# Audio tower kernel: the expert units' gate turns placed four rounds behind their first products, their second products two units behind

## The chip, the cores and the metric

One core of one Trainium2 chip. The metric is the device time of one execution in microseconds (us); lower is better. The kernel is written by hand: each engine has its own instruction stream, and semaphores order the streams.

## The reference

A batch of 16 audio signals goes through three layers, with 750 positions of width 192 each:

```python
power = |rfft(frames * window)|**2;  h = log(power @ mel + 1e-6) @ dct @ w_proj + b_proj
n = layernorm(h)                                   # attention, 12 heads of 16
q, k, v = n @ V_Q @ U_Q + bq, n @ V_K @ U_K + bk, n @ V_V @ U_V + bv
h = h + softmax((q @ M_U) @ (M_V @ k.T) / 4) @ v
n = layernorm(h)                                   # 8 routed experts and a shared one
w, idx = gate(n)                                   # 2 experts of 8 for each position
h = h + sum_k w[k] * expert[idx[k]](n) + shared(n)
# expert: a = (n @ W1 + B1) * (n @ W3 + B3); glu(a) @ W2 + B2
```

## The kernel before

After a front part (spectrum and first layer of all signals), the kernel runs a loop over 16 batches b (one signal each) with three **sections** g = 0, 1, 2 (four heads each). A section has 24 **rounds** k. A round issues an A tile (scores whose row maxima VectorE takes, L1235, for a later section), a B tile (scores that ScalarE turns into exponentials, L1022), and in every second round from 6 on a half of the values' product. `schedule` builds the list of tiles of a section, `net_tiles` gives it the tiles of the feed-forward layer of the batch before, and every engine walks the same list in the same order. Tile number p writes PSUM slot p % 3, so TensorE may write it only when the reader of tile p - 3 is done (`slot_read`, `tile_read`).

The feed-forward layer of a batch has 13 **units** of up to two tiles of 125 or 128 rows: u = 0 to 2 for the shared expert, u = SH + r with r = 0 to 9 for the routed rows, which lie sorted by expert. A unit goes through these steps:

- **X(t, .)**: TensorE turns the unit's rows (L1745), ScalarE copies them (`copy_rowsT`, L1038).
- **H(u)**: ten first products on TensorE (lines with wAh, wAl, wBh, wBl), ScalarE copies them out (`copy_h1`, L1044). In the next round VectorE multiplies and clips (`swiglu`, L1390 to L1393), ScalarE takes the tanh (L1065), and in the round after that VectorE forms the gate product (`gate_product`, L1401, L1403).
- **G(u)**: TensorE turns the gates (`turn_gates`, L1776), ScalarE copies them (`copy_ggT`, L1060). G waits for the semaphore `gg_ready` of the gate product.
- **X(., y)**: TensorE makes the second product of unit y; ScalarE copies a routed unit's rows (`copy_y`, L1054), VectorE adds a shared one's (`move_y`).

The ten routed units of batch b-1 start in section 2 of batch b-1 itself (X(SH) after round 3, then H(SH + r) in round 5 + 3r) and end in section 0 of the next batch (H(SH + 7) to H(SH + 9) in its rounds 2, 5 and 8). The shared units have their H in rounds 19 and 22 of section 0 and round 1 of section 1.

What hangs on the last routed unit: SyncE stores its rows (`store_rows`), in its queue behind the load of the next layer's input (`load_hA`, which waits for ScalarE's normalisation steps in rounds 10 to 12 of section 0, L956 and L960). GpSimd then gathers all rows (`gather_rows`, 12 indirect transfers, L796), does `low_rows` (L777) and `route` (to L769), in this order in its one queue. VectorE adds the gathered rows from round 0 of section 1 on (`add_rows`, L1425). TensorE counts positions with tile R after round 8 of section 1 (`place_tile`), for which it needs `route` to be done. After it come the scatter of the rows and X(SH) of the next section 2.

`last_tiles` lists what remains after the last section, `rest` in it the end of the last but one batch's units.

Of the kernel before, what the change touches and what calls it, by code (L numbers as in the profile page):

```python
# [27 lines left out]
H, D = 12, 16  # L28
# [11 lines left out]
SH = J // 2  # L40
U = SH + (NT + 1) // 2
# [26 lines left out]
def net_tiles(section, routed=True, shared=True):  # L68

    inside, after = {}, {}

    def put(table, k, tile):
        table.setdefault(k, []).append(tile)

    def unit(k, u, t, y, d):
        put(inside, k, ("H", u, d))
        if t is not None or y is not None:
            put(after, k, ("X", t, y, d))  # L80

    if section == 2 and routed:
        put(after, 3, ("X", SH, None, -1))
        for r in range(7):
            unit(5 + 3 * r, SH + r, SH + r + 1, SH + r - 1 if r > 0 else None, -1)
            if r < 6:
                put(after, 7 + 3 * r, ("G", SH + r, -1))
    if section == 0 and routed:
        put(after, 1, ("G", SH + 6, -2))
        for r in range(7, 10):  # L90
            unit(3 * r - 19, SH + r, SH + r + 1 if r < 9 else None, SH + r - 1, -2)
            put(after, 3 * r - 17, ("G", SH + r, -2))
        put(after, 11, ("X", None, U - 1, -2))
    if section == 0 and shared:
        unit(19, 0, None, None, -1)
        put(after, 21, ("G", 0, -1))
        unit(22, 1, None, 0, -1)
    if section == 1 and shared:
        put(after, 0, ("G", 1, -1))
        unit(1, 2, None, 1, -1)  # L100
        put(after, 3, ("G", 2, -1))
        put(after, 4, ("X", None, 2, -1))
    return inside, after


# [20 lines left out]
def last_tiles():  # L126


    d = -2
    rest = [[("G", SH + 6, d), ("H", SH + 7, d), ("X", SH + 8, SH + 6, d)],  # L130
            [("G", SH + 7, d), ("H", SH + 8, d), ("X", SH + 9, SH + 7, d)],
            [("G", SH + 8, d), ("H", SH + 9, d), ("X", None, SH + 8, d), ("G", SH + 9, d), ("X", None, SH + 9, d)]]
    d = -1
    prep = [("F", 0), ("F", 1), ("F", 2), ("H", 0, d), ("F", 3), ("H", 1, d), ("G", 0, d), ("X", None, 0, d), ("H", 2, d),
            ("G", 1, d), ("X", None, 1, d), ("G", 2, d), ("X", None, 2, d)]
    routed = [("R", 0), ("X", SH, None, d)]
    for u in range(SH, U):
        t, y = u + 1 if u + 1 < U else None, u - 3 if u - 3 >= SH else None
        if t is not None or y is not None:
            routed.append(("X", t, y, d))  # L140
        routed.append(("H", u, d))
        if u - 2 >= SH:
            routed.append(("G", u - 2, d))
    routed += [("X", None, U - 3, d), ("G", U - 2, d), ("X", None, U - 2, d), ("G", U - 1, d), ("X", None, U - 1, d)]
    return rest + [prep, routed]
# [30 lines left out]
def build(nc, x, melT, dct, w_proj, b_proj, vqT, uqh, vkT, uk, vvT, uv, bqh, bk, bv, muT, mv, gwT, gb,  # L176
# [4 lines left out]
    with ctx:  # L181
        def sb(name, shape, dt):
            return ctx.enter_context(nc.sbuf_tensor(name, shape, dt))
# [34 lines left out]
        rest = sb("rest", [128, 2, NF], fp32)  # L218
# [233 lines left out]
        def _(sp):  # L452
# [35 lines left out]
            def load_hP(m):  # L488
                wait(sp, x_turned, 2 * m)
                sp.dma_start(hP, h0_row(m)).then_inc(hp_loaded, 16)  # L490

            def load_hA(m):
                wait(sp, hA_free, m)
                wait(sp, ln2_ready, m)
                sp.dma_start(hA, h0_row(m)).then_inc(ha_loaded, 16)
# [14 lines left out]
            def load_stacks(m, g):  # L510

                free_at = None if isinstance(m, int) and m == 0 else sp.snap(72 * m + 24 * g - 48)
                used_at = None if isinstance(m, int) and m == 0 else sp.snap(18 * m + 6 * g - 12)
                if g == 0:
                    sp.wait_ge(parts_stored, 64 * (m + 1))
                if free_at is not None:
                    sp.wait_ge(b_done, free_at)
                h0 = g * HG * D
                for s0, n, part in QPARTS:
                    for s in range(s0, s0 + n):  # L520
                        src = qk_dram[bass.ds(m, 1), 0, part, h0:h0 + HG * D, :].rearrange("o (h d) t -> (o d) h t", h=HG)
                        sp.dma_start(qs[16 * s:16 * s + 16, g, :].rearrange("p (h t) -> p h t", h=HG), src).then_inc(stacks_loaded[g], 16)
                for s0, n in KPARTS:
                    for s in range(s0, s0 + n):
                        src = qk_dram[bass.ds(m, 1), 1, s - s0, h0:h0 + HG * D, :].rearrange("o (h d) t -> (o d) h t", h=HG)
                        sp.dma_start(ks[16 * s:16 * s + 16, g, :].rearrange("p (h t) -> p h t", h=HG), src).then_inc(stacks_loaded[g], 16)
                if g == 0:
                    sp.wait_ge(v_stored, 16 * (m + 1))
                if used_at is not None:
                    sp.wait_ge(pv_done, used_at)  # L530
                src = v_dram[bass.ds(m, 1)].rearrange("o p (g c) -> (o p) g c", g=G3)[:, g]
                sp.dma_start(V[:, g, :, :, 0:D].rearrange("p j h d -> p (j h) d"), src.rearrange("p (q d) -> p q d", d=D)).then_inc(v_loaded[g], 16)

            def load_maxrows(m, g):
                sp.wait_ge(mT_ready, 3 * m + g + 1)
                for c in range(3):
                    dst = qs[KROWS + c:KROWS + c + 1, g, :].rearrange("o (r t) -> o r t", r=TILES)
                    sp.dma_start(dst, mTs[TILES * c:TILES * c + TILES, :]).then_inc(maxrows_loaded[g], 16)

            def load_chunk(m, c):  # L540
                n = HALF * c
                w = min(HALF, NT - n)
                src = xs_dram[m % 2][TT * n:TT * (n + w), :].rearrange("(t p) c -> p t c", p=TT)
                sp.dma_start(hx[:, HALF * (c % 2):HALF * (c % 2) + w, :], src).then_inc(rows_loaded[c % 2], 16)
# [6 lines left out]
            def load_rows_rest(m, c):  # L551

                sp.wait_ge(rows_turned, (U - SH) * m + c + 1)
                load_chunk(m, c)

            def store_rows(m, r):
                u, n = SH + r, 2 * r
                w = min(2, NT - n)
                sp.wait_ge(yt_moved, (U - SH) * m + r + 1)
                dst = ys_dram[m % 2][TT * n:TT * (n + w), :].rearrange("(t p) e -> p t e", p=TT)  # L560
                sp.dma_start(dst, ybuf[:, n:n + w, :]).then_inc(yt_stored, 16)

            def store_y(m):
                sp.wait_ge(y_added, m + 1)
                sp.dma_start(out[bass.ds(m, 1)].rearrange("o (p j) e -> (o p) j e", j=J), hBs[m % 2]).then_inc(y_stored, 16)

            def body(b):

                if b >= 1:
                    load_stacks(b, 2)  # L570
                if b >= 2:
                    for r in range(6, 9):
                        store_rows(b - 2, r)
                if b >= 1:
                    load_hA(b)
                if b >= 2:
                    store_rows(b - 2, 9)
                load_maxrows(b, 1)
                if b + 1 < B:
                    load_stacks(b + 1, 0)  # L580
                if b + 3 < B:
                    load_hP(b + 3)
                if b >= 2:
                    store_y(b - 2)
                load_maxrows(b, 2)
                if b >= 1:
                    load_rows(b - 1)
                if b + 2 < B:
                    store_parts(b + 2)
                    store_v(b + 2)  # L590
                if b + 1 < B:
                    load_stacks(b + 1, 1)
                if b >= 1:
                    store_rows(b - 1, 0)
                    load_rows_rest(b - 1, 2)
                    store_rows(b - 1, 1)
                    load_rows_rest(b - 1, 3)
                    store_rows(b - 1, 2)
                    store_rows(b - 1, 3)
                if b + 1 < B:  # L600
                    load_maxrows(b + 1, 0)
                if b >= 1:
                    store_rows(b - 1, 4)
                    store_rows(b - 1, 5)

            load_hP(1)
            load_hA(0)
# [9 lines left out]
            store_v(1)  # L617
            for b in range(B):
                body(b)
            for r in range(6, 10):  # L620
                store_rows(B - 2, r)
            load_rows(B - 1)
            load_rows_rest(B - 1, 2)
# [1286 lines left out]
```

## Time and profile before

| what | us |
|---|---|
| median of 3 runs (lowest to highest) | 3407.48 (3394.77 to 3417.08) |
| the profiled execution, its own time | 3401.09 |
| its span, first to last instruction | 3399.3 |
| TensorE busy | 2706.2 (80%) |
| VectorE busy | 1900.7 (56%) |
| ScalarE busy | 1767.9 (52%) |
| GpSimd busy | 1196.8 (35%) |

The granted TensorE clock was 0.897 of full speed in the mean. No engine is busy all the time, so the table alone doesn't say what bounds the kernel: shares are means over stages, and the order of waits in each stage has to be read.

### The profile page before, as it was taken

What the parts mean: (1) busy time and instruction counts of PE and PEld (TensorE: products, weight loads), DVE (VectorE), ACT (ScalarE), POOL (GpSimd) and SP (SyncE); (2) the same over time, 40 slices, a digit from 0 to 9 for tenths busy, and PEclk for the clock granted to TensorE, in tenths of its full rate; (3) what the DMA queues carried; (4) which work ended last, traced back from release to release, by engine and by line L of the source; (5) the groups of instructions that cost most, each with busy time, mean ns of one, the idle gap of its engine ahead of it and who ended that gap; (6) DMA issues with size and microseconds to landing.
All of it is one profiled execution on the core that took longest, in us unless ns stands there. A gap on an engine that the chain in (4) does not pass through costs nothing.

```text
span 3399.3 us, 47624 instructions
## 1 busy us (share of the span) xinstructions
PE 2706.2 (80%) x16017; PEld 1462.3 (43%) x16017; DVE 1900.7 (56%) x3756; ACT 1767.9 (52%) x2707; POOL 1196.8 (35%) x1528
## 2 busy tenths in 40 slices
PE   4868988888888888888888788888888888888724
PEld 2433444444444444444444444444444444444312
DVE  3326665655656565655656564655656575756222
ACT  1123665656565555656565565556565565555513
POOL 2171142432416162432516161433416160605151
PEclk8677998999989898989989898999999899999857
DMA  6325333332423323332423333333324224331112
GB/s 168 112 64 110 71 51 94 68 108 59 108 53 88 83 65 94 68 107 57 114 49 91 78 67 91 74 102 67 108 50 108 58 62 110 64 81 48 59 33 79
DMA packets 379464, 273.59 MB, mean 80 GB/s; under 512 B 211712, under 2 KB 359376, under 8 KB 379232
## 3 DMA queue, kind: packets, MB, share of 16 engines
q1 hardware_dynamic: 331934, 214.55, 26.7%
q0 software_dynamic: 46400, 55.54, 6.3%
q8 instruction: 138, 2.26, 0.3%
q14 instruction: 94, 0.77, 0.1%
q10 hardware_dynamic: 898, 0.47, 0.1%
HBM read 154.42 MB, written 114.74 MB: 79 GB/s over the span
## 4 chain that ended last, share of the span: by engine, by line
PE 44%; DVE 15%; POOL 14%; issue 13%; ACT 7%; DMA 4%; SPq 2%; DVEq 0%; POOLq 0%; ACTq 0%
PE ps L1485 40%; POOL parts L796 5%; DVE negm L1235 4%; ACT big L1022 3%; DVE hh L1390 3%; PE ps L1776 2%; DMA ys_scratch<-parts 2%; PE ps L1745 2%; DVE gg L1403 2%; DVE ga L1401 2%; DVE hh L1392 1%; POOL xs_scratch L788 1%; ACT hx L956 1%; DMA h_scratch<-h0t 1%; DVE hh L1393 1%
## 5 line engine op out<-in xcount | busy, mean ns | idle before, releaser
L1235 DVE TENSOR_REDUCE negm<-ps 125x1 f32<-125x750 f32 x1152 | 1073.2, 935 | 898.3 <-PE ps L1485 894.0
L1022 ACT ACTIVATE big<-ps 125x750 f32<-125x750 f32 x1152 | 902.3, 793 | 410.5 <-PE ps L1485 409.1
L1485 PE MATMUL ps<-ks,qs 96*125 96x375 bf16 x2304 | 618.4, 352 | 106.8 <-issue 30.9
L1485 PE MATMUL ps<-qs,ks 99*125 99x375 bf16 x2304 | 605.7, 345 | 32.5 <-DVE negm L1235 17.1
L1485 PE MATMUL ps<-big,V 125*32 125x375 f32 x4608 | 523.8, 529 | 0.1
L1044 ACT ACTIVATE h1s<-ps,wsc 128x768 f32<-128x768 f32 (+2 forms) x208 | 182.3, 876 | 508.9 <-PE ps L1485 508.9
L1485 PEld LDWEIGHTS ps<-qs,ks 99*125 99x125 bf16 x2304 | 267.3, 139 | 404.2 <-issue 229.6
L1485 PEld LDWEIGHTS ps<-ks,qs 96*125 96x125 bf16 x2304 | 284.9, 144 | 284.9 <-issue 80.8
L690 POOL TENSOR_TENSOR h0t<-h0t,onrm 125x384 f32<-125x384 f32 x48 | 48.0, 1001 | 1019.7 <-DVE onrm L1266 1019.7
L796 POOL DMA_INDIRECT parts<-ys_scratch,dest x192 | 237.1, 1235 | 304.5 <-DMA ys_scratch<-parts 250.6
L1776 PE MATMUL ps<-idf,gg 128*96 128x128 f32 (+1 forms) x400 | 92.0, 314 | 285.3 <-DVE gg L1403 281.7
L788 POOL DMA_INDIRECT xs_scratch<-hx,dest x192 | 252.2, 1314 | 101.5 <-DVE share L1324 54.0
L1485 PE MATMUL ps<-wAh,xTs 128*128 x608 | 187.8, 399 | 7.8 <-issue 2.9
L1038 ACT ACTIVATE xTs<-ps 128x1024 f16<-128x1024 f16 (+1 forms) x160 | 156.9, 981 | 70.0 <-PE ps L1745 68.3
L1776 PEld LDWEIGHTS ps<-idf,gg 128*96 128x96 f32 (+1 forms) x400 | 38.9, 137 | 350.0 <-issue 167.0
L1485 PE MATMUL ps<-w2e,ggT 97*128 (+1 forms) x800 | 179.9, 347 | 11.4 <-ACT ggT L1060 11.3
L1390 DVE TENSOR_TENSOR hh<-h1s 128x384 f32<-128x384 f32 (+2 forms) x208 | 127.3, 612 | 109.4 <-ACT h1s L1044 108.7
L1060 ACT ACTIVATE ggT<-ps 96x256 f32<-96x256 f32 (+1 forms) x208 | 77.3, 372 | 191.4 <-PE ps L1776 190.7
L1485 PEld LDWEIGHTS ps<-big,V 125*32 125x32 f32 x4608 | 93.6, 111 | 168.8 <-issue 158.2
L1485 PEld LDWEIGHTS ps<-w2e,ggT 97*128 97x128 f32 (+1 forms) x800 | 132.3, 196 | 22.6 <-issue 17.3
L715 POOL TENSOR_TENSOR parts<-rest,parts 128x750 bf16<-128x750 f32 x64 | 96.9, 1515 | 109.5 <-ACT parts L930 109.2
L1230 DVE TENSOR_TENSOR rest<-rest,parts 128x750 f32<-128x750 f32 x64 | 80.5, 1258 | 82.0 <-ACT parts L925 82.0
(225 smaller groups left out, 3811.8 us busy)
## 6 DMA issues: line engine op xcount, KB each, us to landing
hx<-xs_scratch SPq DMA_DIRECT2D x48, 768.0 KB, 4.9
ys_scratch<-parts SPq DMA_DIRECT2D x144, 192.0 KB, 1.9
qs<-qk_scratch SPq DMA_DIRECT2D x288, 93.8 KB, 3.7
ks<-qk_scratch SPq DMA_DIRECT2D x288, 93.8 KB, 4.5
qk_scratch<-parts SPq DMA_DIRECT2D x32, 562.5 KB, 8.7
h_scratch<-h0t SPq DMA_DIRECT2D x16, 562.5 KB
hn<-h_scratch SPq DMA_DIRECT2D x16, 562.5 KB
h0t<-h_scratch SPq DMA_DIRECT2D x16, 562.5 KB
```

The costliest lines, as they stand in the source:

```text
L715: P_.tensor_tensor(parts[0:rows, t, 2, :], rest[0:rows, t % 2, :], parts[0:rows, t, 1, :], op=SUB).then_inc(parts_ready, 1)
L788: P_.indirect_dma_start(out=xs_dram[m % 2], out_offset=bass.IndirectOffsetOnAxis(ap=dest[:, m % 2, n:n + 1], axis=0), in_=xrow[:, n % J, : ...
L796: P_.indirect_dma_start(out=yg[:, k, j, :], out_offset=None, in_=ys_dram[m % 2], in_offset=bass.IndirectOffsetOnAxis(ap=dest[:, m % 2, J * ...
L1022: nc.scalar.activation(halves(probs[:, i % 2, h, :]), slot(s, TP), ACT.Exp).then_inc(exp_done, 1)
L1038: nc.scalar.activation(xTs[:, u % 2, 0:w], ps[:, 2 * s, :].bitcast(fp16)[:, 0:w], ACT.Copy).then_inc(rowsT_ready, 1)
L1044: nc.scalar.activation(h1s[0:r, 0:w, :], ps[0:r, 2 * s:2 * s + w, 0:4 * I], ACT.Identity, scale=wsc[0:r, 6:7]).then_inc(h1_copied, 1)
L1060: nc.scalar.activation(ggT[0:I, n % 2, 0:w], ps[0:I, 2 * s, 0:w], ACT.Copy).then_inc(ggT_ready, 1)
L1230: V_.tensor_tensor(r_, r_, parts[0:rows, t, 0, :], op=SUB).then_inc(rest_ready, 1)
L1235: V_.tensor_reduce(negm[:, n:n + 1], slot(s, TP), axis=AX.XY, op=MAX, negate=True).then_inc(max_done, 1)
L1390: V_.tensor_tensor(hh[0:r, 0:w, :], h1s[0:r, 0:w, 2 * I:4 * I], h1s[0:r, 0:w, 0:2 * I], op=MUL).then_inc(hh_ready, 1)
L1485: return nc.tensor.matmul(o, l, r, start=start, stop=stop)
L1776: ins = nc.tensor.transpose(ps[0:I, 2 * s, TT * i:TT * i + r], gg[0:r, n % 2, i, :], idf[0:r, 0:r])
```

## The change

The tiles are the same in number and work; some stand at another place in the lists. In section 2, G(SH + r) moves from after round 7 + 3r to after round 9 + 3r, that is from two rounds behind its H to four, and behind the next unit's H. The second product moves from the X tile one unit later to the X tile two units later. So G(SH + 5) and the second products of SH + 5 and SH + 6 go over into section 0. There the last gate turns stand after rounds 0, 3, 6, 9 and 11 and the last second product after round 13 (it was after 11). The shared units' gate turns and second products move by one to two rounds. SyncE's stores of rows follow in its queue: unit 5's store stands at the head of the next batch, and the loads of the remaining rows stand ahead of the stores which are now later.

```diff
     if section == 2 and routed:
         put(after, 3, ("X", SH, None, -1))
         for r in range(7):
-            unit(5 + 3 * r, SH + r, SH + r + 1, SH + r - 1 if r > 0 else None, -1)
-            if r < 6:
-                put(after, 7 + 3 * r, ("G", SH + r, -1))
+            unit(5 + 3 * r, SH + r, SH + r + 1, SH + r - 2 if r > 1 else None, -1)
+            if r < 5:
+                put(after, 9 + 3 * r, ("G", SH + r, -1))
     if section == 0 and routed:
-        put(after, 1, ("G", SH + 6, -2))
+        put(after, 0, ("G", SH + 5, -2))
         for r in range(7, 10):
-            unit(3 * r - 19, SH + r, SH + r + 1 if r < 9 else None, SH + r - 1, -2)
-            put(after, 3 * r - 17, ("G", SH + r, -2))
-        put(after, 11, ("X", None, U - 1, -2))
+            unit(3 * r - 19, SH + r, SH + r + 1 if r < 9 else None, SH + r - 2, -2)
+            put(after, 3 * r - 18, ("G", SH + r - 1, -2))
+        put(after, 10, ("X", None, U - 2, -2))
+        put(after, 11, ("G", U - 1, -2))
+        put(after, 13, ("X", None, U - 1, -2))
     if section == 0 and shared:
         unit(19, 0, None, None, -1)
-        put(after, 21, ("G", 0, -1))
-        unit(22, 1, None, 0, -1)
+        unit(22, 1, None, None, -1)
+        put(after, 23, ("G", 0, -1))
     if section == 1 and shared:
-        put(after, 0, ("G", 1, -1))
-        unit(1, 2, None, 1, -1)
-        put(after, 3, ("G", 2, -1))
-        put(after, 4, ("X", None, 2, -1))
+        unit(1, 2, None, 0, -1)
+        put(after, 2, ("G", 1, -1))
+        put(after, 3, ("X", None, 1, -1))
+        put(after, 4, ("G", 2, -1))
+        put(after, 6, ("X", None, 2, -1))
...
     d = -2
-    rest = [[("G", SH + 6, d), ("H", SH + 7, d), ("X", SH + 8, SH + 6, d)],
-            [("G", SH + 7, d), ("H", SH + 8, d), ("X", SH + 9, SH + 7, d)],
-            [("G", SH + 8, d), ("H", SH + 9, d), ("X", None, SH + 8, d), ("G", SH + 9, d), ("X", None, SH + 9, d)]]
+    rest = [[("G", SH + 5, d), ("H", SH + 7, d), ("X", SH + 8, SH + 5, d)],
+            [("G", SH + 6, d), ("H", SH + 8, d), ("X", SH + 9, SH + 6, d)],
+            [("G", SH + 7, d), ("H", SH + 9, d), ("X", None, SH + 7, d), ("G", SH + 8, d), ("X", None, SH + 8, d),
+             ("G", SH + 9, d), ("X", None, SH + 9, d)]]
...
                 if b >= 2:
-                    for r in range(6, 9):
+                    for r in range(5, 9):
                         store_rows(b - 2, r)
...
                 if b >= 1:
+                    load_rows_rest(b - 1, 2)
                     store_rows(b - 1, 0)
-                    load_rows_rest(b - 1, 2)
+                    load_rows_rest(b - 1, 3)
                     store_rows(b - 1, 1)
-                    load_rows_rest(b - 1, 3)
                     store_rows(b - 1, 2)
-                    store_rows(b - 1, 3)
                 if b + 1 < B:
                     load_maxrows(b + 1, 0)
                 if b >= 1:
+                    store_rows(b - 1, 3)
                     store_rows(b - 1, 4)
-                    store_rows(b - 1, 5)
...
-            for r in range(6, 10):
+            for r in range(5, 10):
                 store_rows(B - 2, r)
```

## Rows read from the trace of the kernel before

**Rows 1.** Waits over the span: who waited for whom: total us, times, longest us.

```profile
PE ps L1776 <- DVE gg L1403: 281.7, 190, 4.2
PE ps L1485 <- POOL earlier L769: 32.1, 10, 29.0
```

**Rows 2.** Windows, round 3 to round 3: length, busy PE, PEld, DVE, ACT, POOL, clock, DMA.

```profile
529.90:606.40 76.50, 62.07 (x395) 34.01 (x394) 36.30 (x83) 40.58 (x63) 8.53 (x9) 0.87 0.38 96
...
1562.10:1622.90 60.80, 50.14 (x310) 26.95 (x310) 40.71 (x86) 37.35 (x63) 29.29 (x40) 0.94 0.37 68
...
2624.30:2702.10 77.80, 64.04 (x394) 34.63 (x394) 36.36 (x83) 40.54 (x63) 8.54 (x9) 0.85 0.37 94
...
2815.80:2882.90 67.10, 53.48 (x396) 31.15 (x394) 34.08 (x68) 40.45 (x63) 1.00 (x1) 1.00 0.43 109
...
2983.20:3053.90 70.70, 58.30 (x396) 32.43 (x395) 34.10 (x68) 40.48 (x63) 0.99 (x1) 0.93 0.38 80
```

**Rows 3.** Windows of 5 us: batch 7's section 2 and section 1, batch 14's section 1.

```profile
1510.00:1515.00 5.00, 5.00 (x35) 3.01 (x33) 1.23 (x2) 2.09 (x3) 4.99 (x6) 0.78 0.06 19
...
1610.00:1615.00 5.00, 3.32 (x24) 0.89 (x22) 4.97 (x6) 1.90 (x4) 4.71 (x6) 1.00 0.66 122
```

```profile
2945.00:2950.00 5.00, 3.35 (x12) 2.94 (x13) 4.15 (x10) 1.18 (x2) 4.68 (x7) 0.58 0.16 15
2950.00:2955.00 5.00, 4.76 (x26) 2.13 (x28) 4.85 (x10) 2.28 (x3) 4.23 (x12) 0.74 0.01 3
```

**Rows 4.** Timeline of TensorE, section 2 of batch 13: start, us; in brackets idle before.

```profile
2827.66 0.39 PE L1776 MATMUL ps<-idf,gg 128*96 128x128 f32 x2 [1.68 <-DVE gg L1403]
...
2853.93 0.49 PE L1485 MATMUL ps<-wAh,xTs 128*128 x2
...
2861.32 0.40 PE L1776 MATMUL ps<-idf,gg 128*96 128x128 f32 x2 [1.71 <-DVE gg L1403]
...
2862.74 0.50 PE L1485 MATMUL ps<-wAh,xTs 128*128 x2
...
2878.50 0.40 PE L1776 MATMUL ps<-idf,gg 128*96 128x128 f32 x2 [0.77 <-DVE gg L1403]
```

**Rows 5.** Groups of ScalarE's instructions by line: count, busy us, mean ns, idle before.

```profile
L1022 ACT ACTIVATE big<-ps 125x750 f32<-125x750 f32 x1152 | 902.3, 793 | 410.5 <-PE ps L1485 409.1
...
L1044 ACT ACTIVATE h1s<-ps,wsc 128x768 f32<-128x768 f32 (+2 forms) x208 | 182.3, 876 | 508.9 <-PE ps L1485 508.9
...
L1038 ACT ACTIVATE xTs<-ps 128x1024 f16<-128x1024 f16 (+1 forms) x160 | 156.9, 981 | 70.0 <-PE ps L1745 68.3
...
L1060 ACT ACTIVATE ggT<-ps 96x256 f32<-96x256 f32 (+1 forms) x208 | 77.3, 372 | 191.4 <-PE ps L1776 190.7
L1054 ACT ACTIVATE parts<-ps 128x384 f32<-128x384 f32 (+1 forms) x160 | 77.0, 481 | 5.2 <-PE ps L1485 5.2
...
L1065 ACT ACTIVATE th<-hh 128x192 f32<-128x192 f32 (+2 forms) x208 | 73.4, 353 | 55.3 <-DVE hh L1392 53.4
```

**Rows 6.** Chain that ended last, 1380 to 1460 us (batch 6): start us, us, what.

```profile
1393.85 0.53 ACT hx L960
...
1394.45 0.29 SPq L495
...
1394.78 6.72 DMA ys_scratch<-parts
...
1401.80 1.35 POOL parts L796
...
1443.06 0.21 POOL earlier L769
...
1443.40 0.28 PE ps L1485 x2
```

**Rows 7.** Timeline of TensorE, two gate turns of batch 7's sections 0 and 1.

```profile
1573.38 0.39 PE L1776 MATMUL ps<-idf,gg 128*96 128x128 f32 x2 [2.19 <-DVE gg L1403]
...
1616.20 0.39 PE L1776 MATMUL ps<-idf,gg 125*96 125x125 f32 x2 [2.48 <-DVE gg L1403]
```

## The prediction, made before the changed kernel was run

> **What bounds the kernel now.** I read four views in this order. The table of waits comes first, because no engine is full: TensorE stood 281.7 us in front of gate turns, waiting for VectorE's gate product, in 190 of them [rows 1]. That is a candidate, not yet a gain: a wait counts only if nothing else would be late at the same place.
>
> The windows by section come next. In the trace, the window from round 3 of section 2 to round 3 of section 0 takes 76.7 us in the mean over batches 1 to 12 (74.2 to 77.9; first and last in [rows 2]). TensorE's granted clock in it is 0.85 to 0.91 of full speed, so it changes between the two levels, 1.2 and 2.4 GHz. Batch 13's section 2 does the same tiles at a clock of 1.00 and takes 67.1 us [rows 2]. So the waits cost twice: by themselves, and because the clock falls after some of them. In the 5 us from 1510 on TensorE is busy throughout and yet runs at 0.78 [rows 3]: the dense first products, which come just behind the gate turn, pay for the wait before them.
>
> The timeline then gives one unit at full clock: from H to the next H 8.81 us, of which 1.71 in front of the gate turn [rows 4].
>
> The chain of waits shows what lies outside section 2. From ScalarE's last normalisation step in section 0 (ends 1394.4) the chain runs through SyncE's load, the store of the last unit's rows (6.72 us to land), GpSimd's twelve gathers, the routing, and ends in tile R at 1443.4 in section 1 [rows 6]. These 49 us contain no part of TensorE's work, and R waited for GpSimd ten times [rows 1]; nine of these sum to 3.1 us (32.1 less the longest, 29.0). So a batch is a ring: 49 us on GpSimd's path, and some 142 us on TensorE's path from R through section 2 to round 12 of section 0, 191 in all. Whatever is saved between round 12 of section 0 and R is worth nothing; what is saved in section 2 counts in full.
>
> **Section 2, waits.** The change removes no instruction. A gate turn four rounds behind its H finds its gate product long done, so the waits on VectorE go: in batch 13 seven of them, from 1.68 to 0.77 us, sum 8.2 [rows 4]. Some come back elsewhere, since tile p still needs the reader of tile p - 3. In the new order A H B X A B G A B the gate turn takes the slot of X, whose two readers on ScalarE take 0.98 and 0.48 us [rows 5]; before, the A tile had that slot, so this wait only changes its owner. The tile after the next A waits for an exponential (0.79) and the next unit's A for the copy of the gates (0.37), which now stands in ScalarE's queue behind the tanh of the following unit [rows 5]. Laying the unit's tiles out by these durations I get 0.3 to 0.5 us of returning waits in some units and none in others, about 1.5 in the section. So 67.1 becomes 67.1 - 8.2 + 1.5 = 60.4 at full clock, say 60. It can't go below TensorE's own busy 53.5 [rows 2]. ScalarE doesn't become the bound: a unit holds 3 x 0.79 + 0.88 + 0.98 + 0.48 + 0.37 + 0.35 = 5.4 us of it [rows 5] in about 7.4.
>
> **Section 2, clock.** No row shows the clock of the new order, so it has bounds. If it stays as it is, the section saves only the waits less what returns: 76.7 - 6.7 = 70. If it goes to 1.00 throughout, 60. I take 61, near the upper end of the gain, because batch 13 kept 1.00 with all its gate waits still in [rows 2], so the old order stands close to the edge, and the new one has shorter gaps; 1 us stays for the wait in the first unit, ahead of which no values' product stands. Saved: 12 x 15.7 = 188. Batch 13 saves 7, batch 14 (70.7 [rows 2]) 10; the last batch, with no A tiles, is left at 2. Sum 207.
>
> **Section 0 up to round 12.** Three routed units end there; the gate turn at 1573.4 waited 2.19 us [rows 7], and the clock of the section is 0.94 of full [rows 2]. ScalarE has the normalisation steps to do and gets one copy more ahead of them, so I take 2.5 us for each of 14 batches (bounds 1 and 4): 35.
>
> **Section 0 from round 12 to R.** The shared units' gate waits, such as 2.48 us at 1616.2 [rows 7], go too, but they lie on TensorE's side of the 49 us, so this gains nothing. Here the change adds a cost: the last second product stands after round 13, not 11. Two rounds of section 0 are 2 x 60.8 / 24 = 5.1 us, and behind this store wait, in GpSimd's queue, the gathers, `low_rows` and `route`, then R, VectorE's `places` and the scatter. But the store was not limited by the second product: it stood in SyncE's queue behind the load which waits for the normalisation of round 12, and took 6.72 us to land behind that load's 562.5 KB [rows 6]. Of 5.1 us I expect 2 to show up as a later issue and most of this to be covered by the transfer in front; I take 1.0 (bounds 0 and 5.1; no gain, as load and steps ahead of it stay). VectorE meets the gathered rows at round 0 of section 1 and will wait there, with the maxima of the A tiles behind it; this lies beside the routing. SyncE's other moves cost nothing: the loads of the remaining rows wait for row turns that stay where they are, ahead of the stores, and the store of unit 5 stands at the place in the queue that unit 6's had.
>
> **A wait that grows.** TensorE will now come to R some 5 us early and stand still. After it comes a dense stretch which today runs at full clock. In batch 14 such a place shows 0.58 and 0.74 for two stretches of 5 us [rows 3]: 5 x 0.42 + 5 x 0.26 = 3.4 us lost as an upper bound; the 5 us from 1610, with TensorE busy for 3.32, stayed at 1.00 [rows 3], which is the lower bound, 0. I take 1.0. Together with the later store 2.0 x 14 = 28.
>
> The Trainium skill, TensorE: Matmul & The Clock Gate, section HAM oscillation, says that waits of the kind put between dense stretches bring the clock down each time. By that rule the stand at R costs the upper 3.4 each batch, and the sum would be 34 us higher; the trace agrees at one place and disagrees at the other [rows 3].
>
> **The end.** After the last section one gate turn and one second product more remain: 2 us, with no other work to hide them.
>
> **Sum.** The profiled execution took 3401.1: 3401 - 207 - 35 + 28 + 2 = 3189. The median of the runs shown is 6 us above it: 3195.
>
> **Rivals.**
> 1. *The clock doesn't change.* The waits go, but the gaps that return keep it falling. Section 2 saves 6.7 in 13 batches, 7 in batch 13 counted as one of these, and 2 in the last: 89. Section 0 saves 1 x 14: 3401 - 89 - 14 + 28 + 2 = 3328, as a median 3334. For it: gate turn, A and B tiles remain a thin stretch between dense ones. Against: batch 13.
> 2. *The wait changes only its owner.* The copy of the gates stands behind a tanh that needs VectorE, and the next unit's A tile needs that copy; were this chain as long as the old gate wait, section 2 would stay at 76.7. Then only the store and the stand at R remain: about 3407, no change. Against: VectorE is busy for half of the section (34 of 67 us [rows 2]), so the tanh is not kept waiting long.
> 3. *The later store rules.* If the landing moves by the whole two rounds, the ring grows by 5.1 us a batch, and with 1 us of lower clock by 6.1 x 14 = 85: 3480 to 3490 if section 2 gains nothing. It decides for slower as soon as sections 2 and 0 save less than 6.1 a batch. For it: the gathers start from that store alone, and R already waits for GpSimd [rows 1, 6]. Against: the load in front of it.
>
> **How the numbers follow.** A difference under about 1% (34 us) can't be told from no change here. Chances: forecast, with section 2 at 58 to 66 us, 0.60; rival 1, 0.21; rival 2, 0.09; rival 3, 0.10. Faster by over 1% is forecast and rival 1, 0.81; within 1% is rival 2, 0.09; slower is rival 3, 0.10. The low end takes section 2 at 59, section 0 at 4 and no cost at R: 12 x 17.7 + 19 + 56 - 2 = 285, so 3122 as a median. The high end is rival 1 with a few us more at R, 3345.
>
> **What would show it.** Right: the wait of gate turns on gate products falls from 281.7 to under 60 us; section 2's windows come to about 61 us with a clock above 0.95; R's wait for GpSimd grows to several us a batch; from the normalisation's end to R stay 49 to 51 us. Wrong: a clock below 0.9 in section 2 (rival 1), as long a wait ahead of A tiles for the copy of the gates (rival 2), a span from normalisation to R of 54 us (rival 3).

## The result, and the profile after

The changed kernel takes 3147.32 us (median of 4 runs, 3134.86 to 3166.67) against 3412.03 us for the kernel before (4 runs): a ratio of 0.9237, 95% interval 0.9174 to 0.9301. The forecast was 3195 us, range 3122 to 3345. The profiled execution has a span of 3136.9 us, 262.4 less than before, where 212 had been forecast.

The windows by section of the changed kernel, round 3 to round 3, are a section 0, 1 and 2 of batch 7, then section 2 of batches 13 and 14 (length, busy PE, PEld, DVE, ACT, POOL, granted clock, DMA share, GB/s):

```profile
1442.75:1500.98 58.23, 49.85 (x313) 27.33 (x312) 42.29 (x87) 38.71 (x66) 28.70 (x42) 0.97 0.41 78
1500.98:1553.38 52.40, 48.65 (x275) 26.37 (x274) 37.87 (x61) 29.62 (x42) 32.56 (x39) 0.97 0.25 74
1553.38:1613.66 60.28, 54.36 (x388) 30.82 (x388) 36.03 (x83) 39.42 (x61) 8.71 (x9) 0.97 0.45 115
...
2583.49:2643.92 60.43, 54.25 (x388) 30.77 (x388) 33.88 (x68) 39.38 (x61) 1.00 (x1) 0.97 0.45 115
...
2741.24:2798.68 57.44, 53.03 (x389) 30.27 (x388) 33.80 (x68) 39.27 (x61) 1.00 (x1) 1.00 0.45 90
```

Beside [rows 2] the same tiles now take about 60 us instead of 77. The clock of section 2 is 0.94 to 1.00 over batches 1 to 14, where batches 1 to 12 had 0.85 to 0.91 before, and batch 13, which had kept its clock before, gains only 6.7 us. TensorE's busy time in the section falls from 62.5 to 54.3 us in the mean over batches 2 to 12 (the same matmuls, run more at the upper level), and its idle time from 14.2 to 6.2. So of the 16.1 us saved in a section, half is clock and half is waiting. In the mean over the same batches a batch takes 171.8 us instead of 190.5: section 2 60.6 (76.7), section 0 59.1 (60.9), section 1 52.1 (53.0).

What TensorE waits for (who waited for whom, us in total, times, longest); first four lines of the changed kernel, then two of the kernel before:

```profile
PE ps L1779 <- DVE gg L1406: 4.3, 4, 1.5
PE ps L1779 <- ACT xTs L1041: 31.3, 47, 1.0
PE ps L1488 <- ACT xTs L1041: 10.8, 19, 1.8
PE ps L1488 <- ACT ggT L1063: 22.3, 44, 1.7
```

```profile
PE ps L1485 <- ACT parts L1054: 26.3, 42, 0.9
PE ps L1485 <- ACT xTs L1038: 20.6, 31, 1.6
```

Of the 281.7 us of [rows 1] 4.3 are left. The gate turn now waits 31.3 us for the slot's reader, the copy of the turned rows (`xTs`). This is mostly an old wait with a new owner: before, the A tile in that slot waited 26.3 and 20.6 us for the two copies. In section 2 these waits come to 2.4 us in the mean over batches 2 to 12 (2.95 before), and 1.4 us of small waits are new. Another 2.3 us, old and new alike, stand ahead of one A tile in each section; what ended them the profile doesn't show.

Where the time was given back is seen in the timeline of TensorE in section 1 of batch 7 (start, length, idle before and its releaser) and in the windows around it:

```profile
1492.28 0.49 PE L1488 MATMUL ps<-qs,ks 99*125 99x375 bf16 x2
1496.01 0.92 PE L1488 MATMUL ps<-w2e,ggT 97*125 97x192 f32 x4 [3.24 <-DVE negm L1238]
```

```profile
1490.00:1495.00 5.00, 2.77 (x20) 1.56 (x12) 3.08 (x4) 2.69 (x4) 4.68 (x8) 1.00 1.11 174
1495.00:1500.00 5.00, 3.79 (x17) 2.92 (x18) 4.28 (x10) 1.45 (x4) 4.13 (x14) 0.74 0.55 53
1500.00:1505.00 5.00, 4.92 (x20) 4.12 (x18) 4.30 (x8) 1.82 (x3) 4.45 (x11) 0.57 0.04 5
```

VectorE, at its first addition of gathered rows, waits for the gathers; the maxima of the next A tile stand behind it, and TensorE's next tile needs that slot. The clock falls behind this stand; in each of batches 2 to 13 it is 0.81 to 0.91 from VectorE's first addition to R. This costs little, because R needs the end of the routing too: it starts 0.15 or 0.16 us behind that end in nine of these twelve batches, 0.4 in the mean. But TensorE has no slack there either. In batch 7 the chain that ended last leaves the gathers through VectorE, and a part of it runs over TensorE's tiles at the lower level (start, us, what):

```profile
1465.63 0.34 ACT parts L1057
1465.99 5.07 DMA ys_scratch<-parts
1471.36 1.35 POOL parts L799
...
1488.37 5.96 DMA parts<-ys_scratch,dest
...
1496.01 0.93 PE ps L1488 x4
...
1499.93 1.25 PE ps L1488 x4
1501.19 1.28 PE ps L1670 x6
1502.47 1.92 PE ps L1488 x6
```

Over batches 2 to 13 the marks of the ring, each read from the timelines, are:

| mean, us | before | after | forecast change | measured change |
|---|---|---|---|---|
| section 2, round 3 to round 3 (batches 2 to 12) | 76.7 | 60.6 | -15.7 | -16.1 |
| round 3 of section 0 to the end of the normalisation | 23.4 | 21.5 | -2.5 | -1.9 |
| end of the normalisation to the first gather | 7.4 | 7.2 | +1.0 (with the next line) | -0.2 |
| end of the normalisation to R | 49.3 | 48.5 | | -0.8 |
| R to round 3 of section 2 | 41.1 | 41.3 | +1.0 | +0.2 |

### The profile page after: what moved, and what is told of

Its sections match the earlier page's. It is cut to its first block, busy times and chain, and to the rows that moved or that the text cites. A ratio compares the mean times of both kernels' runs of the same rounds, so it can differ in the third digit from the quotient of the medians.

```text
span 3136.9 us, 47537 instructions
## 1 busy us (share of the span) xinstructions
PE 2624.6 (84%) x16017; PEld 1439.8 (46%) x16017; DVE 1920.0 (61%) x3756; ACT 1758.7 (56%) x2707; POOL 1192.5 (38%) x1528
## 4 chain that ended last, share of the span: by engine, by line
PE 44%; POOL 13%; DVE 12%; issue 12%; ACT 9%; DMA 8%; SPq 2%; ACTq 0%; POOLq 0%; DVEq 0%
PE ps L1488 41%; POOL parts L799 7%; ACT big L1025 5%; DVE negm L1238 5%; DMA parts<-ys_scratch,dest 2%; DMA ys_scratch<-parts 2%; DMA h_scratch<-h0t 2%; ACT xTs L1041 1%; PE ps L1748 1%; ACT h1s L1047 1%; POOL xs_scratch L791 1%; DVE hh L1395 1%; DVE hh L1393 1%; PE ps L1779 1%; PE ps L1670 1%
## 5 line engine op out<-in xcount | busy, mean ns | idle before, releaser
L1488 PE MATMUL ps<-ks,qs 96*125 96x375 bf16 x2304 | 609.1, 348 | 91.7 <-issue 31.0
L1488 PE MATMUL ps<-big,V 125*32 125x375 f32 x4608 | 490.8, 498 | 0.1
L791 POOL DMA_INDIRECT xs_scratch<-hx,dest x192 | 251.8, 1312 | 95.7 <-DVE share L1327 48.2
L1488 PE MATMUL ps<-w2e,ggT 97*128 (+1 forms) x800 | 186.3, 356 | 88.5 <-DVE negm L1238 55.1
L1393 DVE TENSOR_TENSOR hh<-h1s 128x384 f32<-128x384 f32 (+2 forms) x208 | 112.2, 540 | 102.4 <-ACT h1s L1047 101.7
L1488 PE MATMUL ps<-wAh,xTs 128*128 x608 | 152.5, 333 | 11.8 <-ACT xTs L1041 4.3
L1779 PE MATMUL ps<-idf,gg 128*96 128x128 f32 (+1 forms) x400 | 85.2, 293 | 51.8 <-ACT xTs L1041 31.3
L1748 PE MATMUL ps<-idh,hx 128*128 128x128 f16 x1216 | 95.7, 221 | 34.6 <-DMA hx<-xs_scratch 31.7
L708 POOL TENSOR_TENSOR rstd<-ve,neghalf 125x6 f32<-125x6 f32 x16 | 21.8, 1363 | 256.6 <-DVE ve L1192 256.6
```

What stands on the lines that cost most here:

```text
L791: P_.indirect_dma_start(out=xs_dram[m % 2], out_offset=bass.IndirectOffsetOnAxis(ap=dest[:, m % 2, n:n + 1], axis=0), in_=xrow[:, n % J, : ...
L1393: V_.tensor_tensor(hh[0:r, 0:w, :], h1s[0:r, 0:w, 2 * I:4 * I], h1s[0:r, 0:w, 0:2 * I], op=MUL).then_inc(hh_ready, 1)
L1488: return nc.tensor.matmul(o, l, r, start=start, stop=stop)
L1748: ins = nc.tensor.transpose(o[:, c0:c0 + 128], hx[:, (n + i) % RING, 128 * k:128 * k + 128], idh[:])
L1779: ins = nc.tensor.transpose(ps[0:I, 2 * s, TT * i:TT * i + r], gg[0:r, n % 2, i, :], idf[0:r, 0:r])
```

## The experiments

Each kernel ran beside the kernel before on the same chip; ratios are to it, with 95% intervals.

**The routed part alone.**

```diff
     if section == 0 and shared:
-        unit(22, 1, None, None, -1)
-        put(after, 23, ("G", 0, -1))
+        put(after, 21, ("G", 0, -1))
+        unit(22, 1, None, 0, -1)
     (and section 1's shared tiles as in the kernel before)
```

> The changed kernel with the shared units' gate turns and second products put back to where they stood in the kernel before; the routed units stay as changed. Theory (ring): between the normalisation in round 12 of section 0 and tile R only GpSimd's path counts, about 48 us, so the shared units' waits (1.65, 2.48 and 2.28 us in batch 7 of the kernel before) are worth nothing there: 3140 to 3165 us, as the changed kernel, and 48 to 49 us from the normalisation's end to R. Rival (every gate wait counts): 6.4 us a batch come back, 15 x 6.4 = 96, so about 3240 us.

3162.76 us, 0.9342 (0.9318 to 0.9367). The shared units' waits are back (85.2 us in all on gate products), yet R stands only 49.6 us behind the normalisation in the mean instead of 48.5 (48 to 49 had been expected). The ratio is 0.6 to 1.1% above those of the changed kernel (0.9283 and 0.9237, on other chips). So the ring holds in the main: of 6.4 us of waits a batch about 1 shows. In four of the twelve batches R came 1.3 to 3.7 us behind the end of the routing, so there the other strand, over VectorE and TensorE, was the longer one.

**The shared part alone**, the same lines put into the kernel before.

> The kernel before with only the shared units' gate turns and second products moved as in the change. Theory (ring): no change within 1%, 3395 to 3425 us; section 2 stays at 76 to 78 us and the way from the normalisation's end to R at 49 us, with TensorE waiting longer there for the routing. Rival (every gate wait counts): 6.4 us a batch less, about 3315 us.

3393.10 us, 1.0005 (0.9974 to 1.0037): no change, as the ring has it. The waits on gate products fall from 281.7 to 200.2 us, those of the shared units; the way from the normalisation to R stays at 49.5 us. Section 2, in which nothing was moved, takes 74.9 us in the mean here, not the expected 76 to 78: its clock is 0.85 to 0.98 over batches 2 to 12, so with the old order the section differs by some 2 us between executions.

**The wait kept, TensorE busy in it.**

```diff
 def turn_gates(m, u, s):
     r, n = rows_of(u), U * m + u
+    for _ in range(FILL):          # FILL = 6
+        mm(ps[:, 2 * s, 0:4 * I], idh[:], wAh[:, 0, 0:4 * I])
     pe.wait_ge(gg_ready, n + 1)
```

> The kernel before with six extra matmuls of 384 columns ahead of each wait for a gate product; they write the slot which the gate turn overwrites, so the result is unchanged. 6 x 0.16 = 0.96 us of TensorE work at full clock lies inside waits of 0.6 to 2.5 us: the waits of the schedule stay, but TensorE is busy in them. Theory (the waits cost twice, once by the clock): section 2 keeps a clock near 1.00 and comes to 66 to 69 us as in batch 13, not 77; 11 to 12 sections x 9 = 100 and some in section 0: 3285 to 3330 us. Rival (the wait alone is the cost): the clock may rise but the time stays at 3400 to 3450 us, because dense stretches only end earlier in front of the same waits.

3302.57 us, 0.9740 (0.9718 to 0.9761): the kernel before becomes faster by 2.6% by matmuls whose results are overwritten. Section 2 of batch 7 in this kernel, with the order of the kernel before:

```profile
1621.40:1689.40 68.00, 60.64 (x438) 35.18 (x437) 36.53 (x83) 40.50 (x63) 8.87 (x9) 1.00 0.41 106
```

The clock is 1.00 here (0.95 to 1.00 over batches 1 to 14), the length 68.0 us (69.3 in the mean of batches 2 to 12, where the kernel before has 76.7 and the changed one 60.6). So of the 16.1 us a section about 7.4 are to be had by the clock alone, and 8.7 more by taking the waits away. The split is good to some 2 us, the spread of the old order seen above; the busy and idle times of TensorE give 8.1 and 8.0.

**The second products alone**: routed second products two units behind, all gate turns where they were.

```diff
-            if r < 5:
-                put(after, 9 + 3 * r, ("G", SH + r, -1))
+            if r < 6:
+                put(after, 7 + 3 * r, ("G", SH + r, -1))
     (and so in section 0, in rest, and for the shared units)
```

> Only the routed units' second products are moved two units behind, with the stores that follow; gate turns (routed and shared) stay two rounds behind their first products, where the kernel before had them. Theory: the gain is in the gate turns, so nothing is gained: 3395 to 3430 us, section 2 at 75 to 78 us. Rival (the second product behind a fresh copy of the gates is what costs): section 2 falls by 4 us or more, under 3350 us.

3410.33 us, 1.0074 (1.0041 to 1.0107): no gain, rather a loss of 0.7%. Section 2 is 74.9 us in the mean, as in the trial of the shared part, and its gate turns wait 9.1 us in a section (8.9 before); from the normalisation to R it takes 50.6 us, 1.3 more than before. By itself the later second product is a price, not a part of the gain.

**Three rounds instead of four.**

```diff
-                put(after, 9 + 3 * r, ("G", SH + r, -1))
+                put(after, 8 + 3 * r, ("G", SH + r, -1))
```

> The changed kernel with section 2's gate turns three rounds behind their first products instead of four (after round 8 + 3r, right behind the X tile of the next unit). Theory: the gate product is formed in the second round behind H, so three rounds are as good as four; the gate turn doesn't wait for it, and the time is that of the changed kernel within 1%, 3120 to 3170 us. Rival (the full distance of four is needed): waits of the gate turn on the gate product return and section 2 goes from 60 to 65 us or more, above 3200 us.

3210.96 us, 0.9452 (0.9408 to 0.9496). I missed this one: the gate turns wait for their gate product no more than in the changed kernel (4.3 us in all), the clock of section 2 is 0.93 to 1.00, hardly lower, and still the section takes 65.5 us in the mean. TensorE is idle in it for 10.7 us instead of 6.2. The lines of batch 5's section 2 show why (timeline of TensorE; the third line is VectorE's):

```profile
1256.63 0.38 PE L1779 MATMUL ps<-idf,gg 128*96 128x128 f32 x2
1257.46 0.62 PE L1748 MATMUL ps<-idh,hx 128*128 128x128 f16 x8 [0.45 <-ACT h1s L1047]
...
1267.80 0.94 DVE L1238 TENSOR_REDUCE negm<-ps 125x1 f32<-125x750 f32 x1 [3.68 <-PE ps L1488]
...
1271.52 0.50 PE L1488 MATMUL ps<-wAh,xTs 128*128 x2 [1.51 <-DVE negm L1238]
```

My expectation has the gate turn right behind X; the edit puts it ahead of X. That shifts the rotation of the three slots: X now needs the copy of the first products of the same unit, made just before (2.2 us a section). The A tiles move too: B, G and X stand in one run ahead of the next A tile, VectorE stood idle for 3.68 us before it, and its maxima then come late for H, which needs those of the A tile one round back (3.5 us a section, 0.35 in the changed kernel).

**Three rounds, behind X.**

```diff
-            if r < 5:
-                put(after, 9 + 3 * r, ("G", SH + r, -1))
+            if 1 <= r < 6:
+                put(after, 5 + 3 * r, ("G", SH + r - 1, -1))
```

> The changed kernel with section 2's gate turns three rounds behind their first products, but behind the X tile of that round, where the first trial of three rounds had them ahead of it. Theory (the place in the rotation of slots decides, since the gate product is ready in both): with the gate turn behind X, X no longer waits for the copy of the first products, and section 2 takes 57 to 61 us, as good as four rounds or better: 0.905 to 0.930 of the kernel before. Rival (three rounds are too few): section 2 stays at 64 to 66 us, 0.945.

3172.72 us, 0.9348 (0.9294 to 0.9402); the changed kernel itself on this chip 3143.91, 0.9283 (0.9226 to 0.9340). Section 2 comes to 62.3 us in the mean, against 65.5 with the gate turn ahead of X and 60.0 for four rounds: one tile's place in the same round is worth 3.2 us of the 5.5. My 57 to 61 was too low; the wait of H for the maxima remains, shorter (1.7 us a section, 0.4 with four rounds). Another 8 us went in batch 11, where R to round 3 of section 2 took 49.4 us.

**The changed kernel once more**, for the comparison above and below.

> The changed kernel itself once more, beside the three below on the same chip: 0.918 to 0.930 of the kernel before, as at first.

3143.91 us, 0.9283 (0.9226 to 0.9340), as expected. Section 2 is 60.0 us in the mean here (60.6 at first).

**GpSimd held up ahead of the gathers.**

```diff
 pool.wait_ge(yt_stored, 16 * (U - SH) * (m + 1))
+for _ in range(15):
+    take_wait()
```

> The changed kernel with fifteen one-element operations on GpSimd between the last store's landing and the gathers, 15 x (0.18 + 0.07) = 3.8 us a batch; nothing else changes. Theory (ring): all of it shows, 14 to 15 x 3.8 = 53 to 57 us more, about 3200 us. Rival (TensorE's path sets the time between round 12 of section 0 and R): less than 15 us more, under 3165 us.

3231.59 us, 0.9501 (0.9450 to 0.9552). The first gather comes 10.4 us behind the normalisation (3.2 later), R 54.0 (5.5 later): there is no slack, and more than the delay shows (about 3200 us had been expected). VectorE's waits for gathered rows grow from 69.1 us (39.9 and 29.2) to

```profile
its engine sat idle before it (us, times) until:
  DMA parts<-ys_scratch,dest: 168.6, 16
```

and R then comes 2.9 us behind the end of the routing in the mean (0.15 to 5.7) instead of 0.4. So two strands leave the gathers: the routing on GpSimd, and the additions on VectorE with the maxima and TensorE's tiles behind them. They were level in the changed kernel, and a later landing makes VectorE's the longer. Of the 2.3 us beyond the delay, 1.3 lie between the last gather and VectorE's first addition (7.83 us to land in batch 7, where the changed kernel has 5.96) and 1.1 on the way from there to R. Why the landing takes longer wasn't separated.

**The additions later.**

```diff
-ADD_AT = {0: (0, 2), 1: (2, 3), 2: (3, 5), 3: (5, 7), 5: (7, 9), 6: (9, 11), 7: (11, 12)}
+ADD_AT = {3: (0, 2), 4: (2, 4), 5: (4, 6), 6: (6, 8), 7: (8, 10), 8: (10, 12)}
```

> The changed kernel with VectorE's additions of the gathered rows spread over rounds 3 to 8 of section 1 instead of 0 to 7. Theory (ring): TensorE no longer stands at the second product of round 1 (3.24 us in batch 7) because VectorE doesn't wait there for the gathered rows, but it only comes to R earlier and stands there instead: within 1% of the changed kernel, 3125 to 3165 us. Rival (that stand is a cost of its own): 3 us a batch less, about 3105 us, with R no later than 46 us behind the normalisation.

3186.19 us, 0.9377 (0.9335 to 0.9420): slower than the changed kernel, which neither theory had. R comes as early as in the changed kernel (48.2 us in the mean), as the ring has it. But from R to round 3 of section 2 it takes 43 to 49.5 us in most batches instead of 41.3. The windows ahead of R and behind it in batch 7 (R at 1535.4):

```profile
1525.00:1530.00 5.00, 3.26 (x21) 1.96 (x19) 4.97 (x8) 1.84 (x3) 4.68 (x7) 0.85 0.17 47
1530.00:1535.00 5.00, 4.99 (x19) 2.23 (x18) 4.37 (x8) 1.23 (x2) 4.13 (x13) 0.50 0.22 72
1535.00:1540.00 5.00, 4.11 (x10) 2.47 (x11) 3.48 (x14) 1.59 (x2) 2.05 (x3) 0.50 0.29 100
1540.00:1545.00 5.00, 5.00 (x16) 1.75 (x15) 0.94 (x1) 0.80 (x1) 4.04 (x4) 0.50 0.31 83
```

TensorE has thin work close ahead of R (busy 3.26 of 5 us), the clock falls, and the dense tiles behind R, where TensorE is the bound (busy 5.00 of 5), run at the lower level. In the changed kernel the fall comes earlier, in a stretch that the routing covers.

**The last store ahead of the load.**

```diff
-for r in range(5, 9):
+for r in range(5, 10):
     store_rows(b - 2, r)
 if b >= 1:
     load_hA(b)
-if b >= 2:
-    store_rows(b - 2, 9)
```

> The changed kernel with the last routed unit's store put ahead of the load of the next layer's input in SyncE's queue. In the changed kernel this store takes 5 us to land behind that load, where a store alone takes 1.9. Theory (ring): the gathers start 4 to 5 us behind the normalisation's end instead of 7.2, everything behind them comes 2.5 to 3 us earlier, and R comes 45.5 to 46 us behind it instead of 48.4: 14 x 2.5 to 3 = 35 to 42 us less, 3095 to 3115 us. Rival (GpSimd's path has slack): the gathers start earlier but the time stays at 3135 to 3160 us.

3133.95 us, 0.9221 (0.9175 to 0.9266): not to be told from the changed kernel. The gathers start 3.7 us behind the normalisation in most batches and R comes 46.2 us behind it, about as forecast, but the 35 to 42 us less do not come. The 2.3 us are lost behind R again: 41.3 us there in six batches of twelve, 43 to 48.6 in the others, a mean of 43.4. In batch 7 (R at 1513.0) the clock falls just behind R:

```profile
1510.00:1515.00 5.00, 2.98 (x20) 1.12 (x18) 4.05 (x13) 2.39 (x3) 3.18 (x11) 1.00 0.35 118
1515.00:1520.00 5.00, 4.95 (x10) 2.58 (x10) 1.94 (x6) 0.26 (x1) 2.82 (x3) 0.58 0.31 113
1520.00:1525.00 5.00, 5.00 (x18) 1.91 (x17) 2.72 (x3) 2.73 (x4) 2.11 (x2) 0.50 0.28 77
```

Of the two theories the ring holds; its gain was eaten by the clock, which the next kernel tests.

**The same, and TensorE kept busy around R.**

```diff
 def place_tile(m, s):
+    keep_busy(2 * s, 4)            # 4 matmuls of 384 columns into R's own slot
     pe.wait_ge(mask_ready, m + 1)
...
+    if kind == "P" and k == 2 and ("R", 0) in tiles:
+        keep_busy(2 * s + 1, 6)    # 6 into the unused bank of that slot
     slot_read(tiles, p, b, g, before)
```

> The kernel with the last store ahead of the load, and ten extra matmuls of 384 columns a batch around tile R, so that TensorE stays busy there: four into R's own slot ahead of its wait for the routing, six into the unused second bank of that slot ahead of the wait for the positions. The outputs don't change. In the kernel with the store first alone, the way to R became 2.2 us shorter and the way from R to round 3 of section 2 2.1 us longer in the mean (41.3 us in some batches, 45 to 49 in others). Theory (the clock fell behind R): with TensorE busy it is 41.3 to 42 us in all batches, and the 2.2 us a batch show: 30 us under the changed kernel, 0.912 to 0.917 of the kernel before. Rival (the store's place in the queue delays something behind R): 43 us or more remain, no gain.

3118.75 us (3110.93 to 3125.38), 0.9189 (0.9135 to 0.9243), beside 3143.91 (3139.87 to 3159.83) for the changed kernel on the same chip: the fastest kernel here, by 25 us in the medians. The intervals of the two ratios overlap, but the slowest of its four runs lies 14 us below the fastest of the other's; the expected 0.912 to 0.917 was not quite reached. From R to round 3 of section 2 it is 41.3 us in all of batches 2 to 13, and the way to R stays at 46.2 in the mean. Ten matmuls a batch that compute nothing brought back what the clock had taken.

**Both ideas together.**

> Both together: store first, TensorE busy around R, gate turns three rounds behind and behind X. Theory: the gains add up, since one lies in section 2 and the other on GpSimd's path: 0.90 to 0.92 of the kernel before. Rival (either was no gain): 0.92 or more.

3134.51 us, 0.9251 (0.9198 to 0.9305): faster than three rounds behind X alone (3172.72), but 16 us slower than the store first and TensorE busy. Section 2 stays at 62.1 us as in the trial of three rounds behind X, which was a loss against four rounds (60.0).

## Why the prediction was right, point by point

- **Section 2, waits and clock.** Right, and the larger term: 61 us forecast, 60.6 measured; 207 us in all batches, 215 measured (12 x 16.1 over batches 1 to 12, 6.7, 13.2 and 1.8). The two halves of the argument, that a wait costs by itself and by the clock, were shown apart: with the waits kept and TensorE busy in them the section takes 69.3 us, without the waits 60.6. The returning waits, forecast at 1.5 us a section, measure 1.4. Rival 1 (the clock stays low) is refuted by the clock of 0.94 to 1.00. Rival 2 (the wait changes its owner) is refuted by its own sign: all that TensorE waits for the copy of the gates is 22.3 us, not some 280. Its price of about 3407 didn't follow from its own terms: 3401 + 28 + 2 + 6 is 3437, or 3402 with section 0's 35 us.
- **Section 0 up to round 12.** 2.5 us a batch forecast, 1.9 measured.
- **From round 12 to R.** "The shared units' gate waits gain nothing" held to 1 us a batch (1.0005 for the shared part alone in the kernel before). That these 49 us contain no part of TensorE's work was too strong: a second strand over VectorE and TensorE is level with GpSimd's, so a later landing costs more than itself (3.2 us of delay, 5.5 at R). The ring of rival 3 exists, since holding up GpSimd shows in full; but the later store cost nothing: its place behind the load covered it whole (7.2 us to the first gather instead of 7.4). The 1.0 us that I took measured 0, its lower bound.
- **A wait that grows.** Here a step failed, in its place. I had TensorE standing at R and the clock falling behind it; the stand is at the second product in round 1 of section 1, 3.24 us in batch 7, because VectorE waits for the gathered rows first. The clock falls there to 0.57, in a stretch that costs little beside the routing, and R to section 2 stays at 41.3 us. Two signs that I had named for this did not come: R waited for GpSimd in only four batches (0.66, 0.66, 4.45 and 29.9 us, the last as before), and from the normalisation to R it took 48.5 us, not 49 to 51. The mechanism is real, as the two trials show in which TensorE no longer stands for 3 us at the second product: 43 to 49.5 us behind R in many batches. So my upper bound of 3.4 us was too small, since up to 8.2 were lost. Together with the store this term was +28 us in the sum; measured, -0.6 x 14 = -8. That a cost I had put in came out as a small gain is the largest error of the sum.
- **The rest.** The window from 1510 in [rows 3] lies in section 2 of batch 6, not 7, which changes nothing in its reading. Batch 1, where no gathers lie on the way to R, gained 3.6 us in sections 0 and 1, which I hadn't counted. The end took 4.1 us less where I had 2 more, and the front part, in which nothing was changed, was 4.6 us shorter in this execution. Against the sum, the measured saving in the profiled executions (262.4 us to 212) is 50 more: 36 from the terms around R, 8 from section 2, 14 from these three (3.6, 6.1 and 4.6), less 8 in section 0 up to round 12 (0.6 x 14).

## What to carry to other kernels

A wait of TensorE in front of a dense stretch costs its own length and then the stretch's, if the clock falls: look at the granted clock of the stretch behind a wait before sizing what its removal is worth, and look for another execution of the same tiles at full clock, which prices it without a model. In a pipeline written out as a ring, find the part of the ring that contains no work of the engine you relieve; what you save there is worth little (here 0 to 1 of 6.4 us a batch), and the stand moves to whichever wait comes first in it. Look for a second strand that is nearly as long: it takes over as soon as the first is cut or delayed. When tiles share slots in rotation, moving a tile by one place changes who waits for whom for all the others, and can cost more than the wait that it was to avoid.

## What was not expected of the hardware

Matmuls that compute nothing made the kernel before faster by 2.6% (six of 384 columns ahead of each gate turn, granted clock 0.95 to 1.00 in section 2 instead of 0.85 to 0.91 in batches 1 to 12). Ten a batch around R took the version with the early store from 3134 to 3119 us, on two chips with kernels before at 3396 and 3390 us; the ratios of 0.9221 and 0.9189 are within each other's intervals, and what shows the effect is the way behind R, 43.4 us in the mean without them and 41.3 with them. The fall of the clock isn't steady from batch to batch: with the store first, the same tiles behind R took 41.3 us in six batches and 43 to 48.6 in the other six. GpSimd's delay of 3.2 us ahead of the gathers made R 5.5 us later; why the last gather took longer to land stays open.
